# dt and scores from centred tokens, with x's and z's weights in more pieces

**Trace summary.** How to read it: one execution, slowest core, us unless ns; L and a number is a source line. 1 busy time by engine, 2 the same in 40 slices (tenths; PEclk the granted TensorE clock), 3 DMA queues, 4 the chain that set the end, 5 groups by cost and what they waited for, 6 DMA issues and landing times.

```text
span 82.4 us, 1473 instructions; the slowest of 8 cores (81.8 to 82.4 us)
## 1 busy us (share of the span) xinstructions
PE 77.7 (94%) x496; PEld 63.6 (77%) x496; DVE 58.1 (71%) x137; ACT 55.6 (68%) x127; POOL 49.4 (60%) x50
## 2 busy tenths in 40 slices
PE   6998999999999999997999999999999999999940
PEld 2346889869987999983869898687888988888920
DVE  0374749989893999974999699958444499446450
ACT  2423389499999996699925793699967199534300
POOL 1078458600639419396999979988980200999600
PEclk9999999999999999999999999999999999999999
DMA  0978999999999999999999999999983000000002
GB/s 0 270 156 298 323 303 345 316 338 338 331 313 376 274 199 228 188 335 402 387 298 324 305 304 372 343 324 349 342 326 131 16 0 0 0 0 0 8 0 64
DMA packets 4407, 19.01 MB, mean 231 GB/s; under 512 B 496, under 2 KB 1456, under 8 KB 3248
## 3 DMA queue, kind: packets, MB, share of 16 engines
q1 hardware_dynamic: 3872, 18.57, 71.7%
q10 hardware_dynamic: 528, 0.35, 1.3%
HBM read 18.75 MB, written 0.16 MB: 229 GB/s over the span
## 4 chain that ended last, share of the span: by engine, by line
PE 49%; DMA 34%; ACT 5%; SPq 5%; DVE 2%; issue 1%; ACTq 0%; DVEq 0%
DMA cp<-decay_rows 17%; DMA wx_sb<-in_wx 9%; PE bank L1226 9%; DMA decay_rows<-decay_t 8%; PE bank L1245 7%; PE bank L1169 6%; PE bank L1207 5%; PE bank L1263 5%; PE bank L1197 4%; PE bank L1283 2%; ACT acc L734 2%; PE bank L1181 2%; PE bank L1266 2%; PE bank L1157 2%; ACT wx_hi L822 2%; SPq L320 2%
## 5 line engine op out<-in xcount | busy, mean ns | idle before, releaser
L384 DVE SCALAR_TENSOR_TENSOR acc<-bank,pack_b,acc 128x255 f32<-128x255 f32 (+2 forms) x36 | 14.8, 472 | 1.8 <-ACT acc L734 1.1
L1003 POOL TENSOR_TENSOR acc<-acc,last_tap 128x506 f32<-128x506 f32 x6 | 7.5, 1264 | 9.7 <-DVE acc L384 9.7
L1169 PE MATMUL bank<-wgu_sb,xr 128*128 128x352 f32 x40 | 12.8, 462 | 0.0
L1008 POOL TENSOR_TENSOR m<-m,s_own 128x512 f32<-128x512 f32 x8 | 10.2, 1278 | 2.2 <-DVE m L401 2.2
L1169 PEld LDWEIGHTS bank<-wgu_sb,xr 128*128 128x128 f32 x40 | 7.3, 190 | 3.4 <-issue 0.2
L401 DVE TENSOR_TENSOR_SCAN m<-m,bank 128x512 f32<-128x512 f32 x8 | 9.5, 1203 | 0.0
L992 POOL TENSOR_TENSOR wx_lo<-wx_sb,wx_hi 128x256 fp32r<-128x256 f32 (+1 forms) x8 | 8.0, 1013 | 2.4 <-ACT wx_hi L822 2.3
L734 ACT ACTIVATE acc<-bank,pack_b 128x256 f32<-128x256 f32 x16 | 9.0, 575 | 0.0
L1226 PE MATMUL bank<-wo_sb,cp 128*128 128x256 f32 x32 | 7.8, 382 | 0.0
L1157 PE MATMUL bank<-xrT,wz_sb 128*128 128x128 f32 x64 | 7.6, 275 | 0.0
L1157 PEld LDWEIGHTS bank<-xrT,wz_sb 128*128 128x128 f32 x64 | 7.5, 192 | 0.2
(11 more groups left out here) (152 smaller groups left out, 179.7 us busy)
## 6 DMA issues: line engine op xcount, KB each, us to landing
wgu_sb<-in_wgu SPq DMA_DIRECT2D x5, 704.0 KB, 15.2
wz_sb<-in_wz SPq DMA_DIRECT2D x2, 1024.0 KB, 16.1
m<-decay_rows SPq DMA_DIRECT2D x2, 1024.0 KB, 14.2
wo_sb<-in_wo SPq DMA_DIRECT2D x2, 1024.0 KB, 22.7
mi_sb<-in_mi SPq DMA_DIRECT2D x2, 1024.0 KB, 26.0
wd_sb<-in_wd SPq DMA_DIRECT2D x1, 1792.0 KB, 29.5
wx_sb<-in_wx SPq DMA_DIRECT2D x3, 512.0 KB, 9.0
cp<-decay_rows SPq DMA_DIRECT2D x2, 512.0 KB, 13.0
```

Source lines behind the costliest of these rows:

```text
L384: ins = dve.scalar_tensor_tensor(a, pb[:, jj * SEQ:jj * SEQ + SEQ - s], conv_w[:, tile, TAPS - 1 - s:TAPS - s], a, ALU.mult, ALU.add)
L1003: made(pool.tensor_tensor(place, place, last_tap_place(unit)[:, :, TAPS - 1:SEQ], ALU.add), "last_tap_ready")
L1008: made(pool.tensor_tensor(m[:, d, :, :], m[:, d, :, :], s_own[:].unsqueeze(1).to_broadcast([P, 4, P]), ALU.mult), "m_ready")
L1169: ins = pe.matmul(pb[:, 0:BLK], xnT[:, k, :], w[:, gu, k, :], start=(k == 0), stop=(k == KH - 1))
```

**Timings so far.**

| what | value |
|---|---|
| time, median of 3 runs | 84.56 us (84.48 to 84.57) |
| the profiled execution | 84.31 us, its span 82.4 us on the slowest core (81.8 to 82.4) |
| PE (tensor engine) busy | 77.7 us, 94% |
| DVE (vector) busy | 58.1 us, 71% |
| ACT (scalar) busy | 55.6 us, 68% |
| POOL (GpSimd) busy | 49.4 us, 60% |
| DMA | 19.01 MB, mean 231 GB/s, 4407 packets |
| chain that ended last | PE 49%, DMA 34%, ACT 5%, issue on SP 5%, DVE 2% |

**Computes.**

```python
xn = _layernorm(x)                                  # (x - mean) / sqrt(var + eps)
# Mamba2 branch s
xz = rmsnorm(xn, ln1_w) @ in_proj_w.T               # z | x, B, C | dt
xBC = silu(causal_conv4(xBC) + conv_b)
dt = softplus(dt_proj + dt_bias);  A = -exp(A_log)
h = exp(A * dt) * h + dt * x * B;  y = h @ C + D * x      # scan over tokens
h = rmsnorm(y * silu(z), mnorm_w) @ out_proj_w.T
x1 = xn + h;  s = x1 + (silu(gate) * up) @ mlp_out_w.T
# MoE branch g
scores = sigmoid(xf @ gate_w.T)                     # xf = xn; top 2 of 8, normalised, * 2.5
g = silu(shared + sum(weight * expert))
out = x + s * g
```

**Patch.** dt for prefix and own tokens and the expert scores are formed from the transposed centred tokens (`xcT`, two new bank fills and two new copies, one on ScalarE and one on VectorE) with `w_own`, which now serves both halves and is made on ScalarE instead of GpSimd; rstd is multiplied in behind the product, in `bias_dt` and in the scale of the exponential. The scaled tokens go to a tile of their own, and are transposed after. Warm-up products are 10 + 1 instead of 13 + 2. x's weights come in seven DMAs instead of five, z's in four instead of two; `pack_c` goes behind the fourth of x's pieces, and `gu(3)` goes behind the first load of the decays.

```diff
-WARM = (13, 2)
+WARM = (10, 1)
-WX_CHUNKS = ((0,), (1, "bc"), (2, 3), (4, 5), (6, 7))
+WX_CHUNKS = ((0,), (1, "bc"), (2,), (3,), (4,), (5,), (6, 7))
...
+        xcT, x_normed = acc[:, 0, :, :], acc[:, 1, :, :]
...
-            def load_wz(half):
-                cols = slice(half * DIN // 2, (half + 1) * DIN // 2)
-                sp.dma_start(wz_sb[:, :, cols], wz[half]).then_inc(loaded_wz[half], 16)
+            def load_wz(q):
+                cols = slice(q * DIN // QUADS, (q + 1) * DIN // QUADS)
+                sp.dma_start(wz_sb[:, :, cols], wz[q]).then_inc(loaded_wz[q], 16)
...
             load_wx(0)
             load_wx(1)
-            load_c()
             load_wx(2)
             load_wx(3)
+            load_c()
+            load_wx(4)
+            load_wx(5)
             load_gu(1)
             load_wz(0)
-            load_wx(4)
+            load_wz(1)
+            load_wx(6)
             load_gu(0)
+            load_wz(2)
+            load_wz(3)
+            load_decays(0)
             load_gu(3)
-            load_wz(1)
-            load_decays(0)
             load_carried()
...
-                made(dve.tensor_scalar(xr[:, PRE, :], xr[:, PRE, :], rstd4[:, PRE:PRE + 1], None, ALU.mult), "normed0")
+                made(dve.tensor_scalar(x_normed[:, PRE, :], xr[:, PRE, :], rstd4[:, PRE:PRE + 1], None, ALU.mult), "normed0")
+
+            def place_xc():
+                pb = await_full(dve, ("xc", 1))
+                ins = dve.tensor_copy(xcT[:, 1, :], pb[:, 0:SEQ])
+                is_free(ins, ("xc", 1))
...
-                dve.scalar_tensor_tensor(minus_ratio, rstd4[:, 2:3], -1.0, rstd4[:, 3:4], ALU.mult, ALU.mult)
+                dve.tensor_scalar(minus_rstd, rstd4[:, 2:3], -1.0, None, ALU.mult)
...
-                ins = dve.tensor_tensor(v[:], pb[:, 0:2 * HEADS].rearrange("p (a h) -> p a h", a=2),
-                                        small["dt_bias"].unsqueeze(1).to_broadcast([P, 2, HEADS]), ALU.add)
+                reached(dve, "rstd_ready")
+                for i in (PRE, OWN):
+                    ins = dve.scalar_tensor_tensor(v[:, i, :], pb[:, i * HEADS:(i + 1) * HEADS], rstd4[:, i:i + 1], small["dt_bias"],
+                                                   ALU.mult, ALU.add)
...
             normalise()
+            place_xc()
             own_ratio()
             place_xr()
             bias_dt()
...
+            def own_weights():
...
+                for k in range(KH):
+                    act.activation(w_own[:, k, 0:HEADS], wdt_sb[:, k, :], ACT.Copy, scale=small["ln1"][:, k:k + 1])
+                made(act.activation(w_own[:, :, HEADS:HEADS + NE], wgate_sb, ACT.Copy), "w_own_ready")
...
+            def place_xc():
+                pb = await_full(act, ("xc", 0))
+                is_free(act.activation(xcT[:, 0, :], pb[:, 0:SEQ], ACT.Copy), ("xc", 0))
...
             begin()
+            own_weights()
+            normalise_own_part()
+            place_xc()
             place_xr()
...
             constants()
             rstd()
-            own_weights()
             split_xr()
...
                 pb = await_free(pe, "dt")
-                if unmet(pe, loaded_b, 16):
-                    pe.wait_ge(loaded_b, 16)
-                reached(pe, "xr_placed", 2)
-                for k in range(KH):
-                    pe.matmul(pb[:, 0:HEADS], xrT[:, k, 0:P], wdt_sb[:, k, :], start=(k == 0), stop=(k == KH - 1))
                 reached(pe, "w_own_ready")
                 for k in range(KH):
-                    await_read(pe, ("xr", k))
-                    ins = pe.matmul(pb[:, HEADS:2 * HEADS + NE], xnT[:, k, :], w_own[:, k, :], start=(k == 0), stop=(k == KH - 1))
+                    await_read(pe, ("xc", k))
+                    pe.matmul(pb[:, 0:HEADS], xcT[:, k, 0:P], w_own[:, k, 0:HEADS], start=(k == 0), stop=(k == KH - 1))
+                for k in range(KH):
+                    ins = pe.matmul(pb[:, HEADS:2 * HEADS + NE], xcT[:, k, P:SEQ], w_own[:, k, :], start=(k == 0), stop=(k == KH - 1))
...
             open_clock_gate(WARM[0])
...
+            for n, part in enumerate((OWN, PRE)):
+                reached(pe, "centred", n + 1)
+                for k in range(KH):
+                    pb = await_free(pe, ("xc", k))
+                    ins = pe.transpose(pb[:, part * P:part * P + P], xr[:, part, k * P:k * P + P], ident)
+                    if part == PRE:
+                        is_full(ins, ("xc", k))
+            open_clock_gate(WARM[1])
             for part in (PRE, OWN):
                 reached(pe, f"normed{part}")
                 for k in range(KH):
                     pb = await_free(pe, ("xr", k))
-                    ins = pe.transpose(pb[:, part * P:part * P + P], xr[:, part, k * P:k * P + P], ident)
+                    ins = pe.transpose(pb[:, part * P:part * P + P], x_normed[:, part, k * P:k * P + P], ident)
                     if part == OWN:
                         is_full(ins, ("xr", k))
-            open_clock_gate(WARM[1])
             project_dt()
```

More of the change, by code:

```diff
@@ L61 @@
 FILL_ORDER = (
-    [(("xr", 0), 0), (("xr", 1), 1), ("dt", 2), (("x", 0), 0), (("x", 1), 1), (("x", "bc"), 2), (("x", 2), 3),
+    [(("xc", 0), 3), (("xc", 1), 4), (("xr", 0), 0), (("xr", 1), 1), ("dt", 2), (("x", 0), 0), (("x", 1), 1), (("x", "bc"), 2), (("x", 2), 3),
      ("cum", 4), (("x", 3), 5), (("g", 1), 6), (("up", 1), 7), (("z", 0), 4), (("z", 1), 0), (("x", 4), 3),
@@ L128, in build @@
         ratios = sb("ratios", [P, 3])
-        ratio, minus_ratio, routed_ratio = (ratios[:, n:n + 1] for n in range(3))
+        ratio, minus_rstd, routed_ratio = (ratios[:, n:n + 1] for n in range(3))
         w_own = sb("w_own", [P, KH, HEADS + NE])
@@ L201, in build @@
         loaded_gu = [sem(f"loaded_gu{n}") for n in range(NBLK)]
-        loaded_wz = [sem(f"loaded_wz{n}") for n in range(2)]
+        loaded_wz = [sem(f"loaded_wz{n}") for n in range(QUADS)]
         loaded_wd, loaded_wo = sem("loaded_wd"), [sem(f"loaded_wo{n}") for n in range(2)]
@@ L212, in build @@
         stored = sem("stored")
-        names = ("power_ready", "ones_ready", "stats_step", "var_ready", "rstd_ready", "centred", "normed0", "normed1",
+        names = ("power_ready", "ones_ready", "stats_step", "var_ready", "rstd_ready", "centred", "xc_placed", "normed0", "normed1",
                  "xr_placed", "v_ready", "ratio_ready", "xn_ready", "w_own_ready", "xr_high", "xr_low", "first_zeroed", "exp_a_ready", "neg_ready", "e_ready", "u_ready", "ln_ready",
@@ L800, in begin, with normalise_own_part @@
                 act.preload_act_table_set("natural_log_exp_and_others")
+            def own_weights():
+                if unmet(act, loaded_a, 16):
+                    act.wait_ge(loaded_a, 16)
+                if unmet(act, loaded_b, 16):
+                    act.wait_ge(loaded_b, 16)
+                for k in range(KH):
+                    act.activation(w_own[:, k, 0:HEADS], wdt_sb[:, k, :], ACT.Copy, scale=small["ln1"][:, k:k + 1])
+                made(act.activation(w_own[:, :, HEADS:HEADS + NE], wgate_sb, ACT.Copy), "w_own_ready")
+            def normalise_own_part():
                 reached(act, "rstd_ready")
                 reached(act, "centred")
-                made(act.activation(xr[:, OWN, :], xr[:, OWN, :], ACT.Copy, scale=rstd4[:, OWN:OWN + 1]), "normed1")
+                made(act.activation(x_normed[:, OWN, :], xr[:, OWN, :], ACT.Copy, scale=rstd4[:, OWN:OWN + 1]), "normed1")
+            def place_xc():
+                pb = await_full(act, ("xc", 0))
+                is_free(act.activation(xcT[:, 0, :], pb[:, 0:SEQ], ACT.Copy), ("xc", 0))
             def exponent_a():
@@ L836, in score_exp @@
                 reached(act, "v_ready")
-                is_free(act.activation(score[:], pb[:, 2 * HEADS:2 * HEADS + NE], ACT.Exp, scale=minus_ratio), "dt")
+                is_free(act.activation(score[:], pb[:, 2 * HEADS:2 * HEADS + NE], ACT.Exp, scale=minus_rstd), "dt")
             def decays():
@@ L1031, in rstd @@
                     made(pool.tensor_tensor(rstd4[:, cols], var4[:, cols], power[:, cols], ALU.pow), "rstd_ready")
[L1033 to L1037, removed]
-                for k in range(KH):
-                    pool.tensor_scalar(w_own[:, k, 0:HEADS], wdt_sb[:, k, :], small["ln1"][:, k:k + 1], None, ALU.mult)
-                made(pool.tensor_copy(w_own[:, :, HEADS:HEADS + NE], wgate_sb), "w_own_ready")
             def rstd_of_g():
@@ L1151, in gate_z @@
                 pb = await_free(pe, ("z", q))
-                if unmet(pe, loaded_wz[2 * q // QUADS], 16):
-                    pe.wait_ge(loaded_wz[2 * q // QUADS], 16)
+                if unmet(pe, loaded_wz[q], 16):
+                    pe.wait_ge(loaded_wz[q], 16)
                 for n in range(4):
@@ L1409, in halves @@
     def halves(w):
-        return np.stack(np.split(w, 2, 2 if w.shape[1] == KH else 1))
+        return np.stack(np.split(w, 2, 1))
     shared = {
@@ L1415 @@
         "wgu": gu,
```

(2 more changed lines are left out.)

**Effect.** The kernel now needs 5.2% more time.

The changed kernel takes 88.87 us (88.39 to 93.84, 4 runs) where the kernel before takes 84.52 us. The ratio is 1.052 (95% interval 1.046 to 1.058): it is 5% slower. A ratio with an interval uses the undisturbed runs alone, those in which no die lags the other and the time is within 1.5% of the kernel's fastest, and since in this kernel one core with a stretch at the lower clock can also look disturbed, medians over all runs are given beside it where that matters.

The account below looks back on a forecast made before the run. The tensor engine, full from 39 to 60 us behind cp's landing, bounds the kernel. Small pieces delay cp 0.1 us, earlier decays may gain 0.2; the end moves -0.1 us, giving 84.5 us, range 83.7 to 85.3.

Parts of the forecast that it names:

- What sets the end: Tensor engine, 39 to 60 us: full for 21.00 us, beginning behind the carried decays in cp, whose DMA lands at 38.12 us.
- The lead of the new product: Start of the kernel: x's projection starts 0.6 us sooner, the decay chain 0.7 us sooner.
- Ahead of cp the queue carries the same bytes, gu(3) only moving behind the first decays: DMA queue ahead of cp: bytes unchanged by the reordering, queues already full in 16.2 to 22.0 us at 336 GB/s.
- given back at cp: Tensor engine at cp: the 0.6 us of lead ends there as waiting; the end moves by only -0.1 us.
- 1.1 us of idle time ahead of cp: Tensor engine ahead of cp: the 0.6 us of lead becomes a wait of 1.1 us.
- My bound of 1.3 us for 2 KB pieces: About 3 MB of weights: all at 294 instead of 336 GB/s would land cp 1.3 us later; 0.1 counted.
- the strongest way to a slower kernel: Weight loads: smaller pieces cost half the 1.3 us bound, cp lands 0.6 us later, 85.2 us; chance of slower 0.38.

**Why the prediction was wrong.**

**Main cause.** The changed kernel is slower because moving one 704 KB load, `gu(3)`, behind the first load of the decays makes cp, the carried decays, land later, and because the tensor engine, which now waits up to 3.2 us for it, comes out of some of these waits at half its clock. The slowest core first uses cp at 40.7 us, against 38.2 us before. With that one load put back and all else of the change kept, the ratio is 1.010 (0.999 to 1.021) instead of 1.052. With the new product and the old pieces of x's and z's weights, moving that load alone takes the ratio from 1.0025 (0.997 to 1.008) to 1.0195 (1.013 to 1.026).

**What sets the end: right.** I had said that the tensor engine's full stretch begins behind cp and that cp's landing sets the end. In every kernel that had no extra products in that wait, a core that waited for cp ended 43.9 to 44.5 us after its first use of cp's data, if its clock stayed at 2.4 GHz.

**The lead of the new product: there.** I put x's projection 0.6 us earlier, and the decays 0.7 us. As a mean over the eight cores x's projection starts at 7.8 us instead of 8.3 us, and the first load of the decays is issued at 21.7 us instead of 22.4 us. On the slowest core the projection starts at 7.88 us instead of 8.20 us, though its tokens arrived later: VectorE's statistics start at 4.00 us against 3.40 us. Counted from there it is 3.88 us against 4.80 us, a lead of 0.9 us. The rows (start us, us, instructions), first the kernel before, then the changed one:

```profile
3.40 0.75 DVE L451 BATCH_NORM_STATS2 stats<-x_sb 128x6 f32<-128x256 f32 x2 [2.51 <-DMA x_sb<-in_x]
```

```profile
4.00 0.75 DVE L456 BATCH_NORM_STATS2 stats<-x_sb 128x6 f32<-128x256 f32 x2 [3.11 <-DMA x_sb<-in_x]
...
7.88 0.68 PE L1139 MATMUL bank<-xrT,wx_sb 128*128 128x256 f32 x2
```

I said that the lead would be given back at cp. It is, on the cores that wait: the new product with all loads as before measures 1.0025 (0.997 to 1.008). On cores where cp lands early the lead shows, as spans of 80.6 and 80.9 us against 81.8 at best before.

**"Ahead of cp the queue carries the same bytes, gu(3) only moving behind the first decays": the step that failed.** I priced this move at nothing. The sum of bytes was right and the place was not. The sync engine stops at the first decays until they are written, at 22.3 us on the slowest core. Only what was issued ahead of that point can flow in the meantime. What stands behind flows in the stretch in which the decays are broadcast over the partitions, which moves about 200 to 260 GB/s in 26 to 38 us on that core, not the 336 GB/s of 16.2 to 22.0 us in the kernel before. With another 704 KB load put ahead of the wait and `gu(3)` left behind it, cp's first use came 3.3 us later in the mean than with `gu(3)` alone ahead: that prices 704 KB in this stretch. Against the changed kernel it came 2.7 us later, the price ahead of the wait; at 336 GB/s it would be 2.1 us (0.72 MB / 336 GB/s, an estimate). The difference is 0.6 us, or 1.2 us with the estimate. The mean first use of cp moved by 0.7 us (38.4 against 37.8 us), by 1.0 us (39.2 against 38.2) and by 0.75 us (38.0 against 37.3) in the three pairs of kernels that differ by this load alone. In the same pairs the mean core moved 0.03, 0.14 and 0.23 MB less in 22 to 26 us and 0.18, 0.26 and 0.32 MB less in 26 to 38 us, so most of what is missing is missing behind the gap. On some cores the queue runs dry in the first of these stretches: a share of 0.23 and 88 GB/s on core 3 of the changed kernel, from 23 to 24 us:

```profile
23.00:24.00 1.00, 1.00 (x9) 0.92 (x8) 1.00 (x4) 1.00 (x3) 0.18 (x1) 1.00 0.23 88
```

On the slowest core the DMA moved 3.70 MB in 22 to 38 us (rates of the stretches times their lengths), against 4.53 MB on the slowest core before. The 0.83 MB that are missing are 2.5 us at 336 GB/s, and cp lands 2.5 us later. Of these, 0.36 MB are missing by 26 us and 0.47 MB behind it.

**The mean for the slowest core: a second miss.** I worked out one landing of cp, for one core, and a kernel on eight cores ends with the worst. The first use of cp spread from 36.6 to 38.2 us before to 35.6 to 40.7 us after. Its mean moved 1.1 us, its latest value 2.5 us. The moved load alone does not make that spread. From the earliest to the latest core it is 5.1 us in the changed kernel (3.5 us when it ran again) and 2.5 us with the load put back, but 2.3 us with the load moved and x's and z's weights in large pieces, in one execution each.

**No term for the clock.** I forecast 1.1 us of idle time ahead of cp (by my own terms, 0.46 + 0.6 - 0.1, it was 1.0 us) and gave it no price. It became 3.2 us on the slowest core, and the granted clock fell behind it to 0.50 (1.2 GHz): an expert block took 3.53 us there, and one of the same size 2.37 us later. Such cores end 45.4 to 45.7 us after their first use of cp, so the fallen clock costs 1.6 us. The Trainium skill, "TensorE: Matmul & The Clock Gate", section "HAM oscillation — how this bites in real kernels", describes this pattern, a wait for a DMA from which the array returns at its lower rate. The traces agree: 0.04 us busy in 3.20 us, then 0.71 and 0.50. The length of the wait did not decide it alone: over all profiled executions the clock fell behind eight waits for cp, of 1.9 to 3.9 us, and stayed up behind seven of 1.9 to 2.8 us. Nor does it need the moved load: with the new product and all loads as before, four of ten runs had one core at 0.978 to 0.980, at 86.15 to 86.42 us, and none of 15 runs of the kernel before beside them did.

The sum then closes on the profiled executions. Before, the slowest core first uses cp at 38.2 us and ends 44.2 us later, at 82.4 us. After, cp is used 2.5 us later, the rest is 44.0 us without the clock, and on this core the clock costs 1.7 us: 82.4 + 2.5 - 0.2 + 1.7 = 86.4 us, the measured span. Against the kernel with `gu(3)` put back: 83.2 us, plus 1.5 us (cp used at 40.7 against 39.2 us), plus 1.7 us of clock, is 86.4 us as well.

**The small pieces: a false worry, as far as tested.** My bound of 1.3 us for 2 KB pieces took the low rate of the first microseconds as theirs, 294 GB/s, where the DMA engines were busy for only 0.89 of the stretch. In 16.2 to 22.0 us, as a mean over the cores, the kernels with all the 2 KB pieces moved 331 to 336 GB/s and those with 4 KB pieces 335 to 342 GB/s, all at a share of 1.00 to 1.03. With `gu(3)` put back and all the small pieces kept the ratio is 1.010. With z's pieces back at 4 KB the median moved from 87.47 to 87.59 us. The Trainium skill, "DMA: Bandwidth & Descriptors", section "Specifications", gives 512 B as the smallest transfer at full rate; by that rule 2 KB pieces cost nothing, and the run with z's pieces agrees within its scatter. I had also made the small pieces the strongest way to a slower kernel, at 85.2 us: a later cp was right, the reason was wrong, and its 0.6 us is a quarter of cp's 2.5 us and a seventh of the loss of 4.35 us.

**What stays open.** Why the cores differ so much: whether a core is late follows neither from a gap in its own queue (one with a share of 0.35 used cp at 38.3 us, one without a gap at 39.7 us) nor from when its decays were issued. Whether x's smaller pieces add to the loss once `gu(3)` is behind the decays: the changed kernel's 1.052 stands against 1.0195 for the one with large pieces, but the two did not run side by side; by the medians of all runs it is 1.037, on one chip, against 1.027 on another. Why the broadcasts' stretch is slow was not tried.

**What to carry to other kernels.**

A queue that one engine feeds in order has a wait in it like any other engine: what is issued ahead of a semaphore wait can flow during the wait, and what is moved behind it flows in whatever stretch follows, so price a reordered load by both stretches and not by its bytes (704 KB cost 2.7 us here ahead of the wait and 3.3 us behind it). Put nothing more than needed between that wait and the transfer that the tensor engine waits for next. Forecast a multi-core kernel by the slowest core's landing, and give a wait of some microseconds on the tensor engine a term for the clock behind it (here about 1.6 us, when it fell); shortening the work in front of a DMA wait lengthens just that wait.

**What the hardware did that I had not expected.**

- The stretch in which the decays are broadcast moved 202 to 260 GB/s in 26 to 38 us on the slowest core of the changed kernel, at a DMA share near 1.0, where 16.2 to 22.0 us, with weights, moved 313 GB/s on that core and 336 GB/s on the slowest core before.
- A DMA's time from issue to landing can differ by 5 us between cores that run the same program: the two halves of cp took 9.6 and 11.5 us on core 0, and 13.5 and 16.8 us on core 1, in one execution.
- A load moved without changing the sum of bytes raised the slowest of eight spans by 3 us in the profiled executions (83.2 to 86.4 us), but the mean of the eight only from 81.9 to 82.8 us.
